# Cross-attention on eight cores: the maxima's low part between reciprocals and spreading, and rows moved between two steps

## The diff under test

In a round's step 5, VectorE's `invert` is cut in two. The reciprocals stay where they were, the spreading (`spread_out`) now comes after `low_max`. In round 6, step 0 has one row instead of two and step 1 three instead of two; in step 0 VectorE's second half of the pair's addition comes behind the step's rows.

```diff
-ROWS_AT = [...] + [(1, 3, 2, 2, 1, 2, 2, 2), (2, 2, 2, 2, 2, 0, 0, 0), (0,) * 8]
+ROWS_AT = [...] + [(1, 3, 2, 2, 1, 2, 2, 2), (1, 3, 2, 2, 2, 0, 0, 0), (0,) * 8]
...
                 nc.vector.reciprocal(recip_row[:], sums_t[:].rearrange("p (j c) -> p j c", c=D)[:, :, 0]).then_inc(norm, 1)
+
+            def spread_out(x):
+
                 dve.wait_ge(norm, 2 * x + 1)
                 spread = misc if x < LAST - 1 else sums_t[:]
                 nc.vector.transpose(spread, recip_row[:].unsqueeze(2).to_broadcast([P, CH // D, D])).then_inc(norm, 1)
...
                             invert(x - 1)
                         if s == TURN_AT and x < LAST:
                             low_max(x + 1)
+                        if s == NORM_AT[x] and x > 0:
+                            spread_out(x - 1)
                         if s == SCALE_AT[x] and x > 0:
                             scale_out(x - 1)
...
             split_wo(WO_EARLY)
             invert(LAST)
+            spread_out(LAST)
             scale_out(LAST)
```

More of the change, by code:

```diff
@@ L49 @@
 Q_OUT_AT, WQ_HI_AT, WQ_LO_AT = 1, 7, 2
-ROWS_AT = [(2, 3, 2, 2, 1, 2, 2, 3)] + [(1, 3, 2, 2, 1, 2, 2, 3)] * 4 + [(1, 3, 2, 2, 1, 2, 2, 2), (2, 2, 2, 2, 2, 0, 0, 0), (0,) * 8]
+ROWS_AT = [(2, 3, 2, 2, 1, 2, 2, 3)] + [(1, 3, 2, 2, 1, 2, 2, 3)] * 4 + [(1, 3, 2, 2, 1, 2, 2, 2), (1, 3, 2, 2, 2, 0, 0, 0), (0,) * 8]
 LEADS = [6] + [7] * 5 + [6] * 2
```

## What the kernel has to compute

```python
q = hidden_state @ Wq + bq
k = encoder_hidden_state @ Wk + bk
v = encoder_hidden_state @ Wv + bv
q = q.reshape(b, l, KVH, GROUPS, HD).transpose(0, 2, 3, 1, 4)
k = k.reshape(b, s, KVH, HD).transpose(0, 2, 1, 3)
v = v.reshape(b, s, KVH, HD).transpose(0, 2, 1, 3)
scores = jnp.einsum('bkgld,bksd->bkgls', q, k) * scale
scores = scores + encoder_attention_mask[:, :, None, :, :]
attn = jax.nn.softmax(scores, axis=-1)
out = jnp.einsum('bkgls,bksd->bkgld', attn, v)
out = out.transpose(0, 3, 1, 2, 4).reshape(b, l, H)
x = out @ Wo + bo + hidden_state
mu = jnp.mean(x, axis=-1, keepdims=True)
var = jnp.var(x, axis=-1, keepdims=True)
return (x - mu) * jax.lax.rsqrt(var + EPS) * gamma + beta
```

## Where the time went without the edit

| what | value |
|---|---|
| time, median of 3 runs | 376.95 us (376.42 to 377.4) |
| the profiled execution: its own time | 376.93 us |
| its span on the core shown | 374.1 us |
| TensorE matmul busy | 355.2 us (95%) |
| VectorE busy | 298.2 us (80%) |
| ScalarE busy | 204.7 us (55%) |
| GpSimd busy | 234.5 us (63%) |
| chain that ended last | PE 69%, DVE 18%, issue 6% |

### One profiled run, no edit

The page is one execution under the profiler, slowest core; times in us unless marked ns, Lnnn a source line. Parts: engine busy times, 40 slices in busy tenths (PEclk is TensorE's granted clock), DMA queues, the critical chain, the costliest instruction groups (busy, mean ns, idle before and its releaser), DMA issues.

```text
span 374.1 us, 5213 instructions; the slowest of 8 cores (373.5 to 374.3 us)
## 1 busy us (share of the span) xinstructions
PE 355.2 (95%) x1850; PEld 220.0 (59%) x1850; DVE 298.2 (80%) x441; ACT 204.7 (55%) x364; POOL 234.5 (63%) x93
## 2 busy tenths in 40 slices
PE   2989999999999999999999999999999999999992
PEld 2868899875465455536545654664443333578882
DVE  2676579968869997997998899797896639994984
ACT  4665595126755666665666666466765878440000
POOL 0000520002999999999999999999979859940000
PEclk9999999999999999999999999999999999999997
DMA  7999897201300410220040021012794600000131
GB/s 194 296 312 260 230 245 159 72 4 35 108 1 0 103 42 2 55 87 2 8 135 3 1 62 26 0 29 57 217 262 142 223 5 2 0 0 2 56 113 56
DMA packets 15741, 33.73 MB, mean 90 GB/s; under 512 B 3296, under 2 KB 4832, under 8 KB 15456
## 3 DMA queue, kind: packets, MB, share of 16 engines
q1 hardware_dynamic: 15712, 33.38, 31.5%
HBM read 22.75 MB, written 2.10 MB: 66 GB/s over the span
## 4 chain that ended last, share of the span: by engine, by line
PE 69%; DVE 18%; issue 6%; DMA 3%; SPq 2%; ACT 1%; DVEq 0%
PE sc_q L429 14%; PE sc_k L483 13%; PE out_misc L494 11%; PE out_misc L388 8%; DVE junk L847 8%; PE sc_q L574 4%; PE sc_k L454 3%; PE out_misc L454 3%; PE sc_k L574 3%; DMA x_raw<-xT 3%; PE sc_k L388 2%; PE out_misc L574 2%; PE sc_q L403 2%; DVE wo_hi L897 2%; PE out_misc L507 1%
## 5 line engine op out<-in xcount | busy, mean ns | idle before, releaser
L772 POOL TENSOR_TENSOR probs<-probs 128x1024 f32<-128x1024 f32 x84 | 215.1, 2581 | 55.6 <-PE out_misc L494 50.7
L697 ACT ACTIVATE probs<-sc_k 128x512 f32<-128x512 f32 x236 | 128.3, 597 | 76.6 <-PE sc_k L483 75.4
L847 DVE CUSTOM_DVE_ANT_0 junk<-sc_q,mask_q 128x1024 bf16<-128x1024 f32 x122 | 145.9, 1219 | 29.8 <-PE sc_q L429 28.7
L483 PE MATMUL sc_k<-q_stack,k_stack 98*128 98x512 f32 x236 | 84.0, 432 | 0.5 <-ACT probs L697 0.5
L429 PE MATMUL sc_q<-k_stack,q_stack 96*128 96x512 f32 x256 | 77.3, 401 | 3.0 <-DVE row_max L847 1.6
L483 PEld LDWEIGHTS sc_k<-q_stack,k_stack 98*128 98x128 f32 x236 | 39.8, 189 | 60.3 <-ACT probs L697 53.3
L494 PE MATMUL out_misc<-probs,v_sb 128*32 128x512 f32 x512 | 68.2, 604 | 0.1
L429 PEld LDWEIGHTS sc_q<-k_stack,q_stack 96*128 96x128 f32 x256 | 45.7, 189 | 17.8 <-DVE row_max L847 5.9
L763 POOL MEMSET k_stack<- 2x8192 f32 x1 | 6.9, 6934 | 41.6 <-DVE wv_lo L825 41.6
L888 DVE TENSOR_TENSOR probs<-probs 128x1024 f32<-128x1024 f32 x14 | 26.6, 1902 | 2.9 <-PE out_misc L494 2.9
L494 PEld LDWEIGHTS out_misc<-probs,v_sb 128*32 128x32 f32 x512 | 10.1, 107 | 20.4 <-issue 19.7
(11 more groups left out here) (110 smaller groups left out, 473.7 us busy)
## 6 DMA issues: line engine op xcount, KB each, us to landing
ctx_raw<-ctxT SPq DMA_DIRECT2D x16, 256.0 KB, 9.7
wq_raw<-wq SPq DMA_DIRECT2D x8, 512.0 KB, 3.7
q_stack<-q_out_hi SPq DMA_DIRECT2D x64, 64.0 KB, 2.0
wo_raw<-wo SPq DMA_DIRECT2D x8, 512.0 KB, 8.7
x_raw<-xT SPq DMA_DIRECT2D x4, 512.0 KB, 10.0
mask_q<-mask SPq DMA_DIRECT2D x4, 512.0 KB, 11.5
q_stack<-q_out_lo SPq DMA_DIRECT2D x32, 64.0 KB, 2.0
x_res<-x_rows SPq DMA_DIRECT2D x1, 2048.0 KB, 8.4
```

The source lines that it names most:

```text
L483: nc.tensor.matmul(k_bank(x, s, h), k_stack[0:R, x, s * P:(s + 1) * P], q_stack[x % 3][0:R, h], start=True, stop=True).then_inc(k_scored, 1)
L697: nc.scalar.activation(probs[:, s, h], k_bank(x, s, h), ACT.Exp).then_inc(exp_done, 1)
L772: nc.gpsimd.tensor_tensor(flat(to)[:, cols], flat(tile)[:, cols], flat(to)[:, cols], ALU.add).then_inc(key_added, 1)
L847: nc.vector.tensor_tensor_reduce(out=(early_junk if early and r % 2 else junk[r % 2])[:], in0=sc_q[r % 2][:], in1=mask_q[:, t], scale=1.0, ...
```

## Forecast, written ahead of the run

TensorE, fed in order, was taken to set the time, with VectorE deciding when two of its waits end. 376.95 + 1.3 (round 6 rows) + 0.4 (step 5, rounds 5 and 6) gave 378.6 us, range 377.0 to 379.8.

## On the chip

Change in run time: +1.6%.

The changed kernel took 383.96 us (median of 9 runs, 382.25 to 409.77) and the kernel before 377.4 us (10 runs, 376.42 to 378.86). The ratio is 1.0158 with a 95% interval of 1.0128 to 1.0188, that is some 6 us slower. The profiled execution took 383.0 us; its slowest core spans 381.2 us, where the kernel before spanned 374.1 us.

A forecast was written before the change was run, and what follows sets the result against it.

The forecast's parts named there:

- The third row in round 6 waits for a maximum behind the pair's addition: Round 6, step 1: the third row starts near 278.25 instead of 276.52; following key scores move 1.7 us, some 0.4 back.
- 1.3 us in the forecast: Round 6, steps 0 and 1: net loss from the new rows, 0.6 us if GpSimd does not slow the addition.
- An addition beside GpSimd: Round 6, pair's second half: 2.36 us beside GpSimd, 1.22 alone; starts at 275.25, ends near 277.0.
- The sum: Whole kernel: 376.95 + 1.3 (round 6 rows) + 0.4 (step 5, rounds 5 and 6) = 378.65 us.
- Nothing I see absorbs the delay: Behind round 6: round 7 has no rows, and nothing seen takes the delay back.
- net at zero: Step 5, rounds 1 to 4: earlier scores and later split put at net zero, within 0.1 us each.
- The three parts: Step 5: TensorE's next scores about 0.5 us earlier, VectorE idle some 0.16 us, ScalarE's split 0.16 us later.
- 0.2 us lost in each: Step 5, rounds 5 and 6: without query projections behind it, VectorE and ScalarE carry the chain; 0.4 us lost in both.
- The range: Whole kernel: 377.0 to 379.8 us, for 8 in 10.
- the other side: ScalarE's split does not hold the chain, TensorE keeps 0.4 us in six rounds, round 6 loses 0.6: 375.2 us.

## Review

### Why the prediction was wrong

The predicted 378.6 us, with 377.0 to 379.8 us, named slower rightly and put the delay where it arose, but the median of 383.96 us lies 5.4 us above it; 1.7 us more than before were forecast, and the ratio of 1.0158 is 6.0 us.

The main cause of the measured loss is TensorE's idle time of 2.2 us in round 6, ahead of the third row's scores, together with the fall of its granted clock to half behind it. With the new rows alone the kernel took 383.06 us (ratio 1.0141); with the same rows and eight useless matmuls in the wait, which kept the clock full, it took 379.0 us (ratio 1.0023). Some 4.0 to 4.5 us of the rows' loss are the clock, and about 1 us is the later row. A second cause comes from the move in step 5, which alone took the kernel to 381.23 us (ratio 1.0107): on some cores an addition of VectorE then loses a race against GpSimd and takes 3.5 instead of 1.2 us. With the whole change and the wait filled in the same way, the clock stayed full in round 6 and the ratio was still 1.0115; three of eight cores of its profiled execution had lost that race. In the profiled execution of the changed kernel itself none had, and its loss is the order of work (2.5 us on every core) and the clock (up to 2.8 us more on five).

Point by point:

- **The third row in round 6 waits for a maximum behind the pair's addition.** Right, in its place and nearly in size. The forecast put the third row 1.7 us later, of which 0.4 us come back. On core 7, whose clock stayed full, it started 3.04 us later (276.38 to 279.42); 1.15 us of that had come in with step 5, as VectorE's first addition already started 1.15 us later (271.73 to 272.88), so the rows gave 1.9 us. By step 5 of the same round 0.3 us had come back. With the rows alone and full clock a core lost 1.5 to 1.9 us in all, against 1.3 us in the forecast.
- **"An addition beside GpSimd" is slowed.** I took it for sharing at half speed and got 277.0 for the end of the pair's second half, 1.75 us. It took 2.27 us: it waits until GpSimd's addition ends, and then takes 1.1 us. The step is mis-sized by 0.5 us, for a wrong picture of the mechanism, and that picture hid the race told of below.
- **The sum stopped there: this is the step that failed.** "Nothing I see absorbs the delay" asked only what could take the delay back, not what the idle time would set off. I took every later matmul at its old duration. On core 3 the granted clock was 0.78 and then 0.54 in the ten microseconds behind the gap, four matmuls took 1.91 us instead of 1.07 us, and 3.0 us were lost there beyond the delay. The kernel before had idle times of up to 0.41 us at this place and full clock on all eight cores.
- **Step 5, rounds 1 to 4: "net at zero".** Mis-sized. The three parts were right: TensorE's next scores 0.58 us earlier, VectorE idle for 0.20 us, ScalarE's split 0.18 us later. But the earlier scores save nothing: the lag grew by 0.19 us in each of these rounds, 0.75 us in four, as much as the split came later.
- **Step 5, rounds 5 and 6: 0.2 us lost in each.** Right where it arises, and not in the sum. With the move alone, a core that lost no race fell back 0.3 us from step 5 to the end of round 5 and 0.2 us in round 6. But the first half of the pair's addition behind round 5 then took 2.0 instead of 2.35 us, as less of GpSimd's addition lay ahead of it, and the whole move cost such a core only 0.6 us by the end. That this comes near the 0.4 us of the forecast is luck, as the terms behind it were others.
- **What step 5 sets off was missing as well.** By itself the move took the kernel to 381.23 us (ratio 1.0107, 1.0047 to 1.0167). It shifts VectorE's addition of the pair by some 0.2 us against GpSimd's chain, onto the start of a GpSimd addition in rounds 2 and 4. Most cores still come first, by 0.03 to 0.08 us, and add in 1.22 us; on core 0 both started at 243.1 us, VectorE needed 3.47 us, TensorE idled for 1.2 us, and the core lost about 2.3 us. With the move left out of just these two rounds the kernel took 378.51 us (ratio 1.0006), and no addition at the end of rounds 2 and 4 was over 1.37 us.
- **The range and the other side.** The range held the sum's errors, and no term of another kind. The other side (375.2 us, TensorE keeping 0.4 us a round) did not come: TensorE fell back by as much as the split on ScalarE came later, which fits a chain through the split.

The two parts do not add up in the time (by the ratios 5.3 us for the rows alone, 4.0 us for the move alone, 6.0 us together): the slowest core counts, and it need not be the same one for both. The Trainium skill, in "TensorE: Matmul & The Clock Gate", section "Part 1: The HAM clock gate", says that TensorE's clock has two levels, 1.2 and 2.4 GHz, and that the busyness of the engine decides between them. The traces agree: the stretches around and behind the gap show 0.50 (1.2 GHz), or a mean between that and 1.00 where the clock changed within the stretch shown.

What stays open: which cores lose the race, and on which the clock falls. Cores 0 and 7 idled for 2.15 and 2.22 us and kept their clock, cores 3 and 5 idled for 2.20 us each and did not. How often the race is lost was seen in profiled executions only: in four of them, of kernels with the move in every round, 7 of 64 additions at the end of rounds 2 and 4 lost it, two of them with the move alone and none in the changed kernel. How much of the changed kernel's loss the race makes in its other runs is open.

### What to carry to other kernels

A wait added to a busy TensorE has two prices, the delay and what the clock does behind it; here, behind idle times of 2.2 to 2.5 us, the second was the larger (up to 2.8 us on a core, where the delay by the rows cost some 1.6 us), and with eight cores it is enough that one of them pays it. When a change moves one engine by a fraction of a microsecond, look at which of its instructions meet another engine's at the SBUF, and how far their starts lie from the other's boundaries: a distance of 0.2 us is not a margin. Read the spans of all cores and not just the slowest, since two causes that hit different cores look like one scattered loss.

### What the hardware showed that I had not expected

- The granted clock fell to half after idle times of 2.2 to 2.5 us of an otherwise busy TensorE, on five of eight cores in the changed kernel and on seven of eight with the rows alone; after 1.02 us in round 6 it fell on none. Idle times of 1.21 to 1.24 us behind a lost race, seven in all, were followed by a fall in two cases, within 3 us.
- Eight useless matmuls of 1.98 us in all, in a wait, were worth 4.0 to 4.5 us of the kernel's time.
- VectorE's addition of 1024 columns from SBUF took 1.22 us when it came first, and up to 3.50 us when a GpSimd addition of 2.4 us was under way. GpSimd waits in the same manner: on core 7 of the changed kernel its addition that started at 273.76, with VectorE's still running until 274.88, took 3.38 us.
- A few hundredths of a microsecond decided the race. VectorE lost it where its recorded start lay between 0.01 us behind and 0.03 us ahead of GpSimd's (7 of 64), won it in some cases at 0.03 us and in all from 0.04 us on. A loss went with a span of 377.9 us on one core, beside 374.9 us on another that won; 0.6 us of that difference was there before the first round that the move touches.
